# Dividing two encoder streams by pairs of batches instead of by depth, with new turns and separate counts for the first loads

### What is the reference?

```python
x = L0_attn_x
xn = _layernorm(x)
s = _L0_attn_ref(xn, ...)            # q, k, v, slot weights, scan, Wo
g = _silu(_L0_ffn_ref(xn, ...))      # top 8 of 16 experts and a shared one
x = x + s * g
xn = _layernorm(x)
# _L1_attn_ref(xn, ...):
h = math.sqrt(d) * xn + _sinusoidal_pos_emb(t, d)
for i in range(4):                   # depth
    a = linear_attention(layernorm(h) @ Wq[i], @ Wk[i], @ Wv[i]) @ Wo[i]
    h = h + a
    h = h + relu(layernorm(h) @ W1[i] + b1[i]) @ W2[i] + b2[i]
s = _layernorm(h)
g = _silu(_L1_ffn_ref(xn, ...))      # two windowed-attention layers
x = x + s * g
```

### Which lines change?

Layer 1: encoder stream i takes the pairs i and 2 + i through all four depths (job n: pair 2 * (n % 2) + i, depth n // 2), and no stream waits for the other. Its input is its own output of two jobs before. Layer 0: the identity has a load and a count of its own, the weights of the first matmuls another (`first_loads`), and the rest are in `loads`, waited for where they are first used; the large memset of kv_chunks comes after the others as a turn of its own; VectorE's scaling of w_out moves into the read-out stream. The turns of both layers are new on every engine (each new string has as many letters as its streams need; they are left out here). In the diff's two parts on enc(i) the first is TensorE's, with the same index by depth on ScalarE and GpSimd, and the second VectorE's.

```diff
-        pairs = [(tables[:], const[0]),
-                 (w_q[:], w["Wq"]), (w_k[:], w["Wk"]), (w_kv[:, 0:D], w["Wk"]), (w_kv[:, D:2 * D], w["Wv"]),
-                 (w_f2[0:GDK], w["Wf2"]), (w_f2[64:64 + GDK], w["Wf2"]), (w_f2[32:32 + GDK, 0:D], w["Wg2"]),
+        first_pairs = [(w_q[:], w["Wq"]), (w_k[:], w["Wk"]), (w_kv[:, 0:D], w["Wk"]), (w_kv[:, D:2 * D], w["Wv"])]
+        pairs = [(tables[:, P:], const[0][:, P:]), (w_f2[0:GDK], w["Wf2"]), (w_f2[64:64 + GDK], w["Wf2"]), (w_f2[32:32 + GDK, 0:D], w["Wg2"]),
...
             def _(sync):
-                sync.wait_ge(init, 1)
-                for dst, src in fg_pairs:
-                    sync.dma_start(dst, src).then_inc(wide_loads, 16)
+                sync.dma_start(ident, const[0][:, 0:P]).then_inc(ident_load, 16)
+                sync.wait_ge(fg_clear, 1)
+                for dst, src in fg_pairs + first_pairs:
+                    sync.dma_start(dst, src).then_inc(first_loads, 16)
                 for dst, src in pairs:
                     sync.dma_start(dst, src).then_inc(loads, 16)
...
                 def slot_attention():
+                    sync.wait_ge(chunks_clear, 1)
                     for b in range(B):
...
             def _(pe):
                 def slot_attention():
-                    pe.wait_ge(loads, N_LOADS)
-                    pe.wait_ge(wide_loads, N_FG)
+                    pe.wait_ge(ident_load, 16)
...
+                        if b == 0:
+                            pe.wait_ge(first_loads, N_FIRST)
                         job = (b, "fg1")
...
+                        if b == 0:
+                            pe.wait_ge(loads, N_LOADS)
                         G.wait_emptied(pe, (b, "fg1"))
...
             def _(pool):
                 pool.memset(w_fg[:], 0.0)
+                pool.drain().then_inc(fg_clear, 1)
...
-                pool.memset(kv_chunks[:], 0.0)
                 pool.drain().then_inc(init, 1)
                 pool.wait_ge(init, 1)
+
+                def clear():
+                    pool.memset(kv_chunks[:], 0.0)
+                    pool.drain().then_inc(chunks_clear, 1)
+                    yield
...
             def _(dve):
-                dve.wait_ge(loads, N_LOADS)
-                dve.tensor_scalar(w_out[:], w_out[:], norm_w[:], None, ALU.mult).then_inc(scaled, 1)
...
                 def slot_attention():
                     step = Chain(dve, SG["step"])
+                    dve.wait_ge(loads, N_LOADS)
...
                 def read_out():
                     step = Chain(dve, SR["step"])
+                    dve.wait_ge(loads, N_LOADS)
+                    dve.tensor_scalar(w_out[:], w_out[:], norm_w[:], None, ALU.mult).then_inc(scaled, 1)
+                    yield
...
                 def enc(i):
                     e, bank, S = EB[i], En[i], SE[i]
                     for n in range(LF * NP):
-                        lf = n // NP
-                        w = e_w[lf][i]
+                        lf, depth = n // NP, n // 2 % LSTEP
+                        w = e_w[lf][depth]
...
                         if n % NP == 0:
-                            pe.wait_ge(enc1_loaded if i else enc_loaded, (16 if i else N_ENC) * (lf + 1))
+                            pe.wait_ge(enc_loaded, N_ENC * (lf + 1))
+                        if n % NP == 2:
+                            pe.wait_ge(enc1_loaded, 16 * (lf + 1))
...
                     for n in range(LF * NP):
-                        lf, p = n // NP, n % NP
+                        lf, depth, p = n // NP, n // 2 % LSTEP, LSTEP * (n % 2) + i
                         x = pair(x_enc, p)
-                        if i:
-                            En[0].wait_emptied(dve, (n, "out2"))
-                        elif lf:
-                            En[1].wait_emptied(dve, (n - NP, "out2"))
+                        if n >= 2:
+                            bank.wait_emptied(dve, (n - 2, "out2"))
                         else:
                             dve.wait_ge(SP["x_enc"], p + 1)
...
                 def final():
                     step = Chain(dve, SZ["step"])
                     for p in range(NP):
-                        En[1].wait_emptied(dve, (NP + p, "out2"))
+                        En[p % LSTEP].wait_emptied(dve, (LF * NP - 2 + p // LSTEP, "out2"))
```

More of the change, by code:

```diff
@@ L286, in layer0 @@
         part = sb("part", P, 2, NT, D)
-        loads, expert_loads, wide_loads = sem("loads"), sem("expert_loads"), sem("wide_loads")
+        loads, expert_loads, first_loads, ident_load = sem("loads"), sem("expert_loads"), sem("first_loads"), sem("ident_load")
         x_loads = [sem(f"x_loads{p}") for p in range(NP)]
-        init, scaled = sem("l0_init"), sem("out_scaled")
-        pairs = [(tables[:], const[0]),
-                 (w_q[:], w["Wq"]), (w_k[:], w["Wk"]), (w_kv[:, 0:D], w["Wk"]), (w_kv[:, D:2 * D], w["Wv"]),
-                 (w_f2[0:GDK], w["Wf2"]), (w_f2[64:64 + GDK], w["Wf2"]), (w_f2[32:32 + GDK, 0:D], w["Wg2"]),
+        fg_clear, init, chunks_clear, scaled = sem("fg_clear"), sem("l0_init"), sem("chunks_clear"), sem("out_scaled")
+        first_pairs = [(w_q[:], w["Wq"]), (w_k[:], w["Wk"]), (w_kv[:, 0:D], w["Wk"]), (w_kv[:, D:2 * D], w["Wv"])]
+        pairs = [(tables[:, P:], const[0][:, P:]), (w_f2[0:GDK], w["Wf2"]), (w_f2[64:64 + GDK], w["Wf2"]), (w_f2[32:32 + GDK, 0:D], w["Wg2"]),
                  (w_out[:], w["Wo"]), (norm_w[:], w["norm_w"].rearrange("(p a) -> p a", a=1)),
@@ L298, in layer0 @@
                         for dst, src in ((w_in_t, w["w_in"]), (w_down_t, w["w_down"]))]
-        N_LOADS, N_FG, N_EXPERTS = 16 * len(pairs), 16 * len(fg_pairs), 16 * len(expert_pairs)
+        N_LOADS, N_FIRST, N_EXPERTS = 16 * len(pairs), 16 * len(fg_pairs + first_pairs), 16 * len(expert_pairs)
         g_jobs = (["x_t", "fg1", "qk", "kv", "f0", "f1", "gate", "mid0", "mid1", "decay", "near0", "near1"]
@@ L812, in moe @@
                             yield
-                turns(TURNS0["gpsimd"], n=norm(), g=slot_attention(), r=read_out(), m=moe())
+                turns(TURNS0["gpsimd"], c=clear(), n=norm(), g=slot_attention(), r=read_out(), m=moe())
             @block.vector
             def _(dve):
-                dve.wait_ge(loads, N_LOADS)
-                dve.tensor_scalar(w_out[:], w_out[:], norm_w[:], None, ALU.mult).then_inc(scaled, 1)
                 def norm():
@@ L1430, in enc @@
                     for n in range(LF * NP):
-                        lf = n // NP
-                        col = e_col[lf][:, i]
+                        lf, depth = n // NP, n // 2 % LSTEP
+                        col = e_col[lf][:, depth]
                         bq, ln_s, ln_b, b1 = col[:, 0:1], col[:, 1:3], col[:, 3:5], col[:, 5:5 + NB]
@@ L1443, in enc @@
                         act.activation(e["q_exp"][:], bank.tile(job)[:], ACT.Exp, bias=bq)
-                        bank.is_emptied(act.activation(e["q_pos"][:], bank.tile(job)[:], ACT.Identity, bias=bq1[:, lf, i:i + 1]), job)
+                        bank.is_emptied(act.activation(e["q_pos"][:], bank.tile(job)[:], ACT.Identity, bias=bq1[:, lf, depth:depth + 1]), job)
                         yield
@@ L1578, in enc @@
                     for n in range(LF * NP):
-                        lf, p = n // NP, n % NP
-                        if p == 0:
+                        lf, depth, p = n // NP, n // 2 % LSTEP, LSTEP * (n % 2) + i
+                        if n % NP == 0:
                             pool.wait_ge(enc_loaded, N_ENC * (lf + 1))
@@ L1584, in enc @@
                             pool.tensor_tensor(e["rstd"][:], e["var"][:], half_pow[:, 0:NQ], ALU.pow).then_inc(S["rstd"], 1)
-                            pool.tensor_tensor(e["xb"][:], pair(x_enc, p), e_row[lf][:, i, 2 + k, :].unsqueeze(1).to_broadcast([P, NQ, D]), ALU.add).then_inc(S["xb"], 1)
+                            pool.tensor_tensor(e["xb"][:], pair(x_enc, p), e_row[lf][:, depth, 2 + k, :].unsqueeze(1).to_broadcast([P, NQ, D]), ALU.add).then_inc(S["xb"], 1)
                             yield
@@ L1684, in enc @@
                             bank.wait_filled(dve, job)
-                            bias = e_row[lf][:, i, 0:2, :].rearrange("p a n -> p (a n)").unsqueeze(1).to_broadcast([P, NT, 2 * D])
+                            bias = e_row[lf][:, depth, 0:2, :].rearrange("p a n -> p (a n)").unsqueeze(1).to_broadcast([P, NT, 2 * D])
                             bank.is_emptied(dve.tensor_tensor(e["kv1"][:, NT * b:NT * (b + 1), 0:2 * D], bank.tile(job)[:].rearrange("p (t n) -> p t n", t=NT), bias, ALU.add), job)
@@ L1842 @@
     "sync": (
-        "ggrgrggrgrrgrgrr"),
+        "ggrgrgrgrgrgrgrr"),
     "tensor": (
[L1845 to L1848, removed]
@@ L1849 @@
-        "rgmmmmgmgggggggmmggmmmmgmmggmmgmgmgmmgmmmgmrmmmrgmgmmgrmmmgrmgmmmgmmgmgmggggmmmmggmmmmggmmggmgmmmgmmmmgrmmggmm"
-        "mmrgmmrmmmmrmmrrrr"),
-    "scalar": (
[L1852 to L1856, removed]
```

(55 more changed lines are left out.)

### Where does the old version spend its time?

One profiled execution on the slowest core, in us unless ns is written; L12 is line 12 of the kernel. 1 busy time (PEld: TensorE's weight loads), 2 busy tenths in 40 slices (PEclk: granted clock), 3 DMA queues, 4 the chain that ended last, 5 costly groups with the idle time before them and its releaser, 6 DMA issues.

```text
span 1279.5 us, 26758 instructions
## 1 busy us (share of the span) xinstructions
PE 1108.2 (87%) x10208; PEld 821.9 (64%) x10224; DVE 975.5 (76%) x2240; ACT 651.2 (51%) x1244; POOL 508.0 (40%) x498
## 2 busy tenths in 40 slices
PE   3897999999999999567988998998999999988965
PEld 1676677777777777435656666576666675665653
DVE  2677687878788768577678877877778887979763
ACT  2562646565565564234554564565556545545422
POOL 3230323333233232274534644554355435445221
PEclk9998999999999999768998999999999999989998
DMA  5012000000000000140000000000000000000000
GB/s 164 7 32 81 10 2 22 1 23 5 12 18 6 5 11 1 36 171 9 12 3 11 13 10 12 11 12 11 1 13 11 1 11 11 12 17 20 9 22 16
DMA packets 25420, 27.32 MB, mean 21 GB/s; under 512 B 8480, under 2 KB 20144, under 8 KB 25296
## 3 DMA queue, kind: packets, MB, share of 16 engines
q1 hardware_dynamic: 24864, 24.84, 6.8%
q10 hardware_dynamic: 432, 0.79, 0.2%
HBM read 16.11 MB, written 2.10 MB: 14 GB/s over the span
## 4 chain that ended last, share of the span: by engine, by line
PE 29%; DVE 18%; ACT 4%; issue 3%; DMA 2%; POOL 1%; SPq 0%; POOLq 0%; DVEq 0%; ACTq 0%
PE bank L1293 4%; PE bank L1265 3%; PE bank L1257 2%; DMA l_s<-l_x 2%; PE bank L1411 2%; PE bank L1303 2%; DVE l_sq L1740 2%; PE bank L1419 2%; DVE sim_max L1766 1%; DVE sim L1772 1%; PE bank L1355 1%; DVE l_qk L1748 1%; DVE l_sq L1746 1%; DVE norm L1736 1%; PE bank L1342 1%
## 5 line engine op out<-in xcount | busy, mean ns | idle before, releaser
L810 POOL TENSOR_TENSOR y<-y,part 128x256 f32<-128x256 f32 x128 | 96.0, 750 | 246.3 <-ACT part L728 245.0
L1601 POOL TENSOR_TENSOR l_turned<-l_qk,l_rot 128x256 f32<-128x256 f32 x128 | 108.8, 880 | 99.5 <-ACT l_qk L1478 99.5
L728 ACT ACTIVATE part<-bank,mix 128x128 f32<-128x128 f32 x272 | 84.6, 367 | 92.5 <-PE bank L596 90.5
L1605 POOL TENSOR_TENSOR rnorm<-norm,half_pow 128x16 f32<-128x16 f32 x32 | 106.4, 3324 | 3.2 <-DVE norm L1737 2.2
L1584 POOL TENSOR_TENSOR e_rstd<-e_var,half_pow 128x4 f32<-128x4 f32 x32 | 36.2, 1131 | 165.4 <-DVE e_var L1127 165.3
L1293 PE MATMUL bank<-l_w,l_h 128*128 128x512 f32 x192 | 95.1, 620 | 5.7 <-ACT l_h L1472 5.2
L596 PE MATMUL bank<-w_down_t,hid 128*128 128x128 f32 x544 | 90.1, 291 | 8.0 <-DVE hid L989 7.3
L596 PEld LDWEIGHTS bank<-w_down_t,hid 128*128 128x128 f32 x544 | 76.7, 196 | 27.2 <-issue 17.3
L587 PE MATMUL bank<-xn_t,w_in_t 128*128 128x256 f32 x272 | 85.4, 396 | 0.8 <-issue 0.8
L719 ACT ACTIVATE tanh_g<-bank 128x256 f32<-128x256 f32 x136 | 52.7, 388 | 58.4 <-PE bank L588 49.7
L588 PE MATMUL bank<-xn_t,w_in_t 128*128 128x256 f32 x272 | 82.3, 385 | 0.0
(11 more groups left out here) (266 smaller groups left out, 2992.8 us busy)
## 6 DMA issues: line engine op xcount, KB each, us to landing
l_v<-l_v SPq DMA_DIRECT2D x32, 130.0 KB, 2.3
e_w<-L_attn_w SPq DMA_DIRECT2D x4, 768.0 KB, 6.8
w_in_t<-L_ffn_w_in SPq DMA_DIRECT2D x4, 512.0 KB, 5.5
kv_chunks<-kv SPq DMA_DIRECT2D x128, 16.0 KB
l_wm<-L_ffn_w SPq DMA_DIRECT2D x2, 789.0 KB, 7.4
l_w<-L_ffn_w SPq DMA_DIRECT2D x2, 768.0 KB, 9.2
w_down_t<-L_ffn_w_down SPq DMA_DIRECT2D x4, 256.0 KB, 5.6
e_row<-L_attn_row SPq DMA_DIRECT2D x2, 512.0 KB, 5.4
```

What stands on the lines that cost most here:

```text
L728: last = act.activation(part[:, n % 2, t, :], M.tile(job)[:, t * D:(t + 1) * D], ACT.Copy, scale=mix[:, p, t, e:e + 1])
L810: ins = pool.tensor_tensor(y[:, p], y[:, p], part[:, n % 2], ALU.add)
L1601: last = pool.tensor_tensor(turned[:, t, hs, to], qk[:, t, hs, src], by, ALU.mult)
L1605: pool.tensor_tensor(rnorm[:, t, :], norm2[:, t, :], half_pow[:], ALU.pow).then_inc(SL["rnorm"], 1)
```

### How fast was the old version?

| | |
|---|---|
| median of three runs | 1285.56 us |
| profiled execution | 1281.68 us (span 1279.5 us) |
| mean granted TensorE clock | 0.953 |
| PE busy | 1108.2 us, 87% |
| PEld busy | 821.9 us, 64% |
| DVE busy | 975.5 us, 76% |
| ACT busy | 651.2 us, 51% |
| POOL busy | 508.0 us, 40% |

### Faster or slower?

Change in run time: -1.5%.

The kernel after the change took 1264.8 us (median of 4, 1261.2 to 1266.0), the one before 1284.3 us (median of 4): the ratio is 0.9847, 95% interval 0.9824 to 0.987, some 19.6 us faster. The profiled execution took 1261.2 us, the shortest of the four, with a span of 1258.8 us.

What follows compares the result with a forecast made beforehand. TensorE was taken to bound the bulk of both layers, leaving gains only at start, seam and tail: 5 + 8 + 3 = 16 us off 1285.6, about 1269 us, range 1255 to 1281.

Steps and rivals of the forecast that it cites:

- the term for the start: Start of the kernel: loads issue 4 us earlier, the first transpose could come 8 us earlier; counted as 5 us.
- the one for the seam: Between the layers: two independent encoder chains fill some of TensorE's idle time, 21 us at 92% busy; counted as 8 us.
- the one for the tail: Last 60 us, 35.3 busy: stream 1's backlog goes, both streams end together, two final blocks near the end; 3 us.
- TensorE is full in the middle: Bulk of both layers: TensorE busy 92% between 680 and 1220 us, so gains come only where it idles.
- The way to be slower: Second layer: turns wait on unready work, half a microsecond in each of 16 batches, 5 us in last finals; 1290 us.

### Why the prediction came out as it did

The change gave 19.6 us, ratio 0.9847 (0.9824 to 0.987); 16 us were forecast, at 1269 us, and 1264.8 us lie within the range. That the sum came so near is in part luck: the term for the start failed and was made up for by turns that had no term, the one for the seam was too large and the one for the tail too small. **The main cause of the measured gain is the second layer's new order of turns.** With the second layer's change alone the kernel took 1267.3 us against 1282.7, ratio 0.9872. With the division by pairs but the old order, its final blocks moved as far as they must, it took 1292.3 us; with the same moved blocks and the old division by depth it took 1292.5 us, and both needed 748 us for the second layer, against 739 before and 725 with the new order. In the old order the division removes a dependence and gains nothing; the new order that goes with it gains 14 us, and 24 us against the old order with late final blocks. What was not tried is a new order for the old division, so how much of the 14 us needs the division is open.

The terms one by one:

- *TensorE is full in the middle, so the change can only win at the start, the seam and the tail.* It won idle time at the seam and the tail (5.0 and 12.9 us). But the middle was not fixed: it went from 92.3% busy (519.2 of 562.5 us) to 90.4% (495.8 of 548.2 us), 9 us more idle. Work drawn to the seam and kept for the tail is missing there. A further 5.4 us of the second layer's 14.3 are shorter busy time of the same matmuls, which the forecast had at nothing.
- *Start, 5 us from earlier loads.* This step failed. The weights' loads issue 4 us earlier, the first transpose starts 10 us earlier and the experts' first matmuls 5 us earlier, as forecast, but this lead doesn't last: with the early loads alone the kernel gained about 2 us (ratio 0.9984, 0.9964 to 1.0003). In its trace the early matmuls end in a stop of 4.3 us until the expert weights are there, and TensorE then runs at 0.57 of its clock from 20 to 45 us, where it had 0.93 before; the lead is gone by 45 us (107 matmuls done, 110 before). The first layer gained all the same, 10.8 us with its change alone, because its turns are new too: with the new turns and late loads it gained 5.4 us (0.9958, 0.9934 to 0.9982), and with early loads and new turns together the granted clock of the same 25 us was 0.83 in one trace and 0.93 in another. The prediction gave those turns no term.
- *Seam, 8 us from a second encoder chain.* Right in kind, too large: in the 120 us around the seam (the border of the two layers) TensorE was busy 88.9 us in place of 83.9. The 10 us in which it waits for the last pair's normalisation stayed (10.3 and 11.3 us), and so did its waits for the local attention's rotated queries and keys (15.9 and 16.2 us from 540 to 680 us), as the prediction said of that chain's own latency.
- *Tail, 3 us.* This term was the one most mis-sized: the last 60 us hold 48.7 busy us in place of 35.8, 12.9 us less idle, of which the middle took back 9. Two things changed there. First, the chain before ran through a transfer with little beside it (TensorE was busy 1.25 of the 5 us from 1237 us):

```profile
1237.14 4.80 DMA l_s<-l_x
1241.96 0.88 DVE l_stats L1122 x4
...
1263.80 3.82 PE bank L1265 x32
1267.65 0.70 DVE x_enc L1727
1268.37 0.88 DVE g_stats L1122 x4
...
1269.94 1.03 POOL g_rstd L1626
...
1272.19 1.64 POOL z_n L1630
```

These are pieces of the chain that ended last, in the kernel before (start us, length us, what). After the change no such transfer stands in the chain of the last 60 us, and both encoder streams still have work for TensorE:

```profile
1228.75 3.81 PE bank L1279 x32
1232.56 0.45 PE bank L1208 x4
1233.03 0.79 ACT e_h L1472
1233.86 3.03 PE bank L1271 x6
...
1249.53 2.93 PE bank L1433 x24
1252.49 0.70 DVE x_loc L1829
1253.21 0.64 ACT z_t L1551
```

Second, the last result was the encoder's, at 1267.7 us, and its mean, variance, scale and bias followed on VectorE and GpSimd, 11.9 us to the end. Now the last result is the local attention's, at 1252.5 us, when the encoder's side of the final product is ready, and 6.3 us remain.
- *The way to be slower: small steps of the second stream delay the local attention, and two final blocks at the end cost 5 us.* The second half of it is real in the old order, where late final blocks cost about 10 us (738.9 to 748.5 us for the second layer). The new order has them as late (the first output is stored at 1202.5 us, 1128.3 before; 1203.2 in the old order with late blocks) and pays nothing that shows. The first half shows too, behind the seam: from 680 us to the end TensorE waited 16.0 us for the local attention's rotated queries and keys, where it had waited 8.8, which may be most of what the middle lost.

The two halves of the change gave 10.8 and 15.4 us alone and 19.6 us together. The second layer took the same time, to 0.1 us, with its change alone and with both; the first layer's length differs by 4 us between two traces of the same code, and why it does is not settled.

### What carries over to other kernels?

Where each engine follows one fixed order, cutting a dependence between streams moves nothing until the order uses it: time the cut with the old order as well, and give the order a term of its own in a forecast. Look at the last 60 us first: which stream ends last, what still follows its result, and what could run beside the last transfer. An earlier start has to be followed past the first instructions: with the early loads alone a lead of 10 us was 5 us at the experts' first matmuls and nothing by 45 us, behind a stop and a spell at TensorE's lower clock. Compare the durations of one and the same matmul to see the clock.

### What did the runs show of the hardware?

With the early loads alone, a start 10 us earlier with a stop of 4.3 us behind it left TensorE at 0.57 of its clock for 25 us, while the kernel that started late had 0.93 over the same time; 91 matmuls took 22.1 busy us where 108 had taken 19.3. How long the low clock lasts is not fixed by such a start: after the same early start, a stop of 3.7 us and the same instructions, a pair of 128x256 float32 matmuls took 0.60 us (full speed) at 26.7 us with both changes and still 1.06 us at 27.3 us with the first layer's alone, where the granted clock was 1.00 from 30 us; with the early loads alone it was 0.65 or less from 30 to 45 us. What decides it is not shown.

The recorded clock can be wrong at the start. In the kernel after the change the record grants 1.00 from 15 to 25 us, while its first pair of expert matmuls, at 20.0 us, takes 1.20 us, as it does with the early loads alone, whose record says 0.50 there, and not the 0.68 us of the kernel before at 25.0 us. In the kernel before, too, a pair of this form took 1.22 us at 21.8 us under a recorded 1.00. There the durations, not the recorded clock, tell the speed.

The granted clock near the end went with the idle time: 0.75 in the last 60 us with 33.3 us busy, 0.86 with 35.8, 0.97 with 48.7. It is part of what late final blocks cost in the old order: the last 32 matmuls that write the encoder's output took 6.63 us in both kernels with late blocks and 3.82 us in the kernel before.
